# Cross attention and slot stage of a perceiver block in one block, with the first tile's products spread over attention's last steps

**Trace summary.** How to read it: one execution, slowest core, us unless ns; L and a number is a source line. 1 busy time by engine, 2 the same in 40 slices (tenths; PEclk the granted TensorE clock), 3 DMA queues, 4 the chain that set the end, 5 groups by cost and what they waited for, 6 DMA issues and landing times. The chain is left out here.

```text
span 376.5 us, 9337 instructions; the slowest of 8 cores (373.6 to 376.5 us)
## 1 busy us (share of the span) xinstructions
PE 357.6 (95%) x3374; PEld 284.8 (76%) x3374; DVE 281.2 (75%) x645; ACT 207.6 (55%) x595; POOL 170.5 (45%) x247
## 2 busy tenths in 40 slices
PE   5999999999999999878899999999999997999996
PEld 5764544446778777557899999999999886779995
DVE  2486999996885766525788888888888897859564
ACT  1333353246884848403567676666666665566662
POOL 1133575751456969400645464456444455543000
PEclk9988999999999999999999999999999999999999
DMA  6957210009800000008000420050004000000000
GB/s 186 317 184 236 84 45 1 0 1 249 277 18 3 2 3 1 2 0 253 2 2 2 152 104 2 2 175 31 3 2 148 3 2 3 0 2 0 3 28 30
DMA packets 6589, 24.05 MB, mean 64 GB/s; under 512 B 2192, under 2 KB 3984, under 8 KB 5520
## 3 DMA queue, kind: packets, MB, share of 16 engines
q1 hardware_dynamic: 6032, 23.29, 19.3%
q10 hardware_dynamic: 512, 0.16, 0.2%
HBM read 22.93 MB, written 0.52 MB: 62 GB/s over the span
## 5 line engine op out<-in xcount | busy, mean ns | idle before, releaser
L691 ACT ACTIVATE a_weights<-a_score_ps,a_peak 128x257 f32<-128x257 f32 x64 | 29.9, 478 | 18.9 <-DVE a_peak L803 18.9
L1100 POOL TENSOR_TENSOR group_low<-staging,group_high 128x512 fp32r<-128x512 f32 (+1 forms) x18 | 33.0, 1846 | 7.2 <-ACT group_high L1537 7.1
L1085 POOL TENSOR_TENSOR s_prob_z<-s_prob,s_inv_z 128x256 f32<-128x256 f32 x16 | 11.8, 740 | 50.6 <-ACT s_prob L1513 50.6
L1816 DVE RECIPROCAL s_inv_z<-s_s_ps 128x256 f32<-128x256 f32 x16 | 28.1, 1755 | 4.0 <-PE s_s_ps L1375 3.6
L361 PE MATMUL q_big_ps<-q_q_full,staging 128*96 128x512 f32 x64 | 30.9, 606 | 0.0
L72 PE MATMUL s_vg_ps<-group_high,rows_low 128*128 128x256 f32 (+1 forms) x90 | 29.6, 329 | 0.0
L71 PE MATMUL s_vg_ps<-group_low,rows_high 128*128 128x256 f32 (+1 forms) x90 | 29.6, 329 | 0.0
L73 PE MATMUL s_vg_ps<-group_high,rows_high 128*128 128x256 f32 (+1 forms) x90 | 29.6, 329 | 0.0
L417 DVE TENSOR_TENSOR q_crossed<-q_big_ps,sin_q 96x1024 f32<-96x1024 f32 x16 | 19.5, 1217 | 11.6 <-PE q_big_ps L361 11.6
L742 POOL TENSOR_TENSOR a_left_over<-keys,a_weights 128x128 f32<-128x128 f32 x32 | 12.9, 402 | 31.5 <-ACT a_weights L691 30.1
L803 DVE TENSOR_REDUCE a_peak<-a_score_ps 128x2 f32<-128x514 f32 x32 | 22.0, 687 | 3.2 <-PE a_score_ps L587 2.7
(11 more groups left out here) (284 smaller groups left out, 1243.5 us busy)
## 6 DMA issues: line engine op xcount, KB each, us to landing
staging<-in_slot_w SPq DMA_DIRECT2D x4, 2304.0 KB, 11.9
staging<-in_wq SPq DMA_DIRECT2D x4, 512.0 KB, 8.5
fold_w<-in_xwo_t SPq DMA_DIRECT2D x1, 2048.0 KB, 10.2
staging<-in_ffn_a SPq DMA_DIRECT2D x1, 1856.0 KB, 9.8
staging<-in_wkq SPq DMA_DIRECT2D x4, 384.0 KB, 7.9
staging<-in_ffn_b SPq DMA_DIRECT2D x1, 1344.0 KB, 8.1
fold_w<-in_fold SPq DMA_DIRECT2D x1, 1024.0 KB, 11.7
staging<-in_ctx SPq DMA_DIRECT2D x2, 512.0 KB, 14.4
```

The lines of the kernel that those rows point to most:

```text
L691: last = act.activation(weights[u % NW][:, e, 0:L], score_ps[:, j, e, 0:L], ACT.Exp, bias=peak[:, u % NS, e:e + 1], accum_out=total[:, u % ...
L1100: pool.tensor_tensor(low, part_of(staging[m % 2], part), high.bitcast(F32), ALU.subtract).then_inc(low_ready[part], 1)
L1816: dve.reciprocal(inv_z[u % 2][:, :], s_ps[:, 256:256 + GM]).then_inc(s["inv_z_ready"], 1)
```

**Starting point.**

| what | value |
|---|---|
| time, median of 3 runs | 376.79 us (376.52 to 376.80) |
| the profiled execution's own time | 378.45 us |
| its span on the slowest core | 376.5 us |
| spans of the cores | 373.6 to 376.5 us |
| TensorE (PE) busy | 357.6 us, 95% |
| VectorE (DVE) busy | 281.2 us, 75% |
| ScalarE (ACT) busy | 207.6 us, 55% |
| GpSimd (POOL) busy | 170.5 us, 45% |

**Reference program.**

```python
x = x + cross_attention(layernorm(x), ctx_512)     # 16 heads, 257 context rows of 64 columns
x = x + slot_attention(layernorm(x))               # 16 heads: DK 64, DV 128, M 64 slots
x = x + ffn(layernorm(x))                          # 8 experts, 2 chosen, and a shared one

# slot_attention
q, k, v, s = h @ Wq, h @ Wk, h @ Wv, clip(h @ Ws, -32, 32)
z = cumlogsumexp(s)                                # along the rows
ok = causal(q k^T) @ exp(s) / exp(z)               # the two scans, in closed form
p = softmax(ok)
o = causal(p / exp(z) exp(s)^T) @ v
o = o * rsqrt(mean(o^2) + 1e-5) * g_norm_weight * silu(h @ Wg)
return o @ Wo
```

**Modification.** Both stages now return or take functions for each engine and run in one block; the barrier and the clearing of semaphores are gone. Attention's step loop calls `between(b, place)`, through which the slot stage puts in work of its own at steps 16 to 19 (B is 16). The last tile's normalisation, turn and split move from the slot stage to the end of attention, as a step for tile 3 like that of the others; its normalised rows are made on GpSimd, before they were made on VectorE. In the slot stage one counting semaphore stands for the weight parts' six, and the load of the third weight group waits for attention's last unit. The tensors of the slot stage are allocated in another order. Some branches that were never taken are removed.

```diff
@@ attend, tensor
+                between(b, 0)
                 if batch(b - 1) is not None:
                     turn_weights(b - 1)
...
+                between(b, 1)
                 if project_at(b) is not None:
                     project(project_at(b), b)
                 if turn_at(b) is not None and batch(b) is not None:
                     turn_rows(turn_at(b), b)
+            between(B + 3, 0)
+            turn_rows(NT - 1, B + 2)
+            between(B + 3, 1)
@@ attend, scalar
+                between(b, 0)
...
+            between(B + 3, 0)
+            high_rows(NT - 1)
@@ attend, gpsimd: stats_at now gives tile 3 at the last step, for root_of and normal
+            if project_at(b) == NT - 1:
+                return NT - 1
...
+            repeat_rows(NT - 1)
@@ attend, vector
+                between(b, 0)
                 if project_at(b) is not None:
...
+            between(B + 3, 0)
+            low_rows(NT - 1)
-        block = ctx.enter_context(nc.Block())
-        block.sync(sync)
...
@@ slots_and_experts, tensor
+            def between(b, place):
+                if (b, place) == (B, 0):
+                    rows_product(0)
+                if (b, place) == (B + 1, 0):
+                    pe.wait_ge(done["widened"], UNITS)
+                    slots_product(0)
+                if (b, place) == (B + 2, 1):
+                    values_product(0)
+                if (b, place) == (B + 3, 0):
+                    rows_product(1)
+                    gates_product(0)
+                if (b, place) == (B + 3, 1):
+                    first_product(0).then_inc(s["pairs_done"], 1)
+                    sums_product(0)
...
+            before.tensor(pe, between)
+                if at(1) and at(1)[0] > 0:
+                    slots_product(at(1)[0])
+                    values_product(at(1)[0])
                 if at(-3):
                     output(at(-3)[0])
+                if at(3) and at(3)[0] > 2:
+                    rows_product(at(3)[0])
+                if at(1) and at(1)[0] > 0:
+                    sums_product(at(1)[0])
+                    gates_product(at(1)[0])
+                if at(3) and at(3)[0] == 2:
+                    rows_product(2)
@@ slots_and_experts, scalar
+            def between(b, place):
+                if b == B:
+                    keep_product(0)
+                if b == B + 1:
+                    keep_slots(0)
+                if b == B + 2:
+                    keep_values(0)
+                if b == B + 3:
+                    keep_product(1)
@@ slots_and_experts, vector
+            def between(b, place):
+                if b == B + 1:
+                    clip(0)
+                if b == B + 2:
+                    dve.tensor_scalar(mask_exact[:, :], mask[:, :], 1.0, None, ALU.mult).then_inc(s["mask_exact_ready"], 1)
...
+                    low_slots(0)
-            i = NT - 1
-            dve.bn_stats(stats[:, i, :], x_sb[:, i, :]).then_inc(s["row_stats_done"], 1)
...
-            dve.tensor_scalar(rows[:, :], x_sb[:, i, :], moments[:, i, 0:1], rstd[:, i:i + 1], ALU.subtract, ALU.mult).then_inc(s["rows_ready"], 1)
@@ slots_and_experts, sync
+            before.sync(sp)
             for n in range(2, NG):
-                for part in PARTS:
-                    until(sp, low_ready[part], n - 2)
+                if n == 2:
+                    sp.wait_ge(done["widened"], UNITS)
+                else:
+                    sp.wait_ge(low_ready, len(PARTS) * (n - 2))
                 sp.dma_start(staging[n % 2][:, :], w["slot_w"][n]).then_inc(group_loaded[n % 2], 16)
@@ perceiver_block
-            semaphores_end()
```

More of the change, by code:

```diff
@@ L123, in make_queries @@
         ident_loaded, query_tables_loaded, key_tables_loaded = sem("q_ident_loaded"), sem("q_query_tables_loaded"), sem("q_key_tables_loaded")
-        wq_loaded, wkq_loaded = ([sem(f"q_{n}_loaded{k}") for k in range(PIECES)] for n in ("wq", "wkq"))
+        wq_loaded, wkq_loaded = ([sem(f"q_{n}_loaded{k}") for k in range(2)] for n in ("wq", "wkq"))
         raw_loaded = [sem(f"q_raw_loaded{k}") for k in range(3)]
@@ L139, in make_queries @@
         FIRST_PIECES = sum(t + 2 < H - 1 for t in keys_at)
-        def shared(h):
-            return sum(k not in own for k in range(h + 1))
         HQ, PQ = H // 4, NP // 4
@@ L483, in rotate_keys, with attend @@
     pool.tensor_tensor(keys[:, piece, :, :, 0, :], direct, swap, ALU.add).then_inc(s["keys_ready"], 1)
-def attend(nc, sem, w, x_sb, queries, keys, last_key, spare, omap, ident, mask, stats, moments, rstd, minus_half, rows_split, staging, split, e_sb, first):
+CrossStage = namedtuple("CrossStage", ["sync", "scalar", "gpsimd", "tensor", "vector", "done", "group_loaded"])
+def attend(nc, sem, w, rows, norm_w, x_sb, queries, keys, last_key, spare, omap, ident, mask, stats, moments, rstd, minus_half, rows_split, staging, split, e_sb, first):
     NJ = NP // 4
@@ L575, in sync, with tensor @@
             sp.wait_ge(group_loaded[1], 16)
-        def tensor(pe):
+        def tensor(pe, between):
             def score(u):
@@ L680, in tensor, with scalar @@
                     turn_rows(turn_at(b), b)
-        def scalar(act):
+            between(B + 3, 0)
+            turn_rows(NT - 1, B + 2)
+            between(B + 3, 1)
+        def scalar(act, between):
             def weigh(u):
@@ L698, in high_keys, with high_rows @@
                 act.activation(keys_t[b % 2][:, 0, :], turn_ps[:, 0:LT], ACT.Copy).then_inc(s["keys_high_ready"], 1)
+            def high_rows(i):
+                act.wait_ge(s["rows_turned"], i + 1)
+                turned = project_ps.rearrange("p (c r) -> p c r", c=DC)
+                act.activation(rows_split[0][:, :, i, 0:P], turned, ACT.Copy).then_inc(s["rows_high_ready"], 1)
             first.scalar(act)
@@ L720, in scalar @@
                 if turn_at(b) is not None:
[L721 to L724, removed]
+                    high_rows(turn_at(b))
+                between(b, 0)
                 if b == 3:
                     first.last_keys_copied(act)
+            between(B + 3, 0)
+            high_rows(NT - 1)
         def gpsimd(pool):
@@ L796, in gpsimd, with vector @@
                     normal(stats_at(b))
-        def vector(dve):
+            repeat_rows(NT - 1)
+        def vector(dve, between):
             def find_peak(u):
@@ L813, in low_keys, with low_rows @@
                 dve.tensor_tensor(low, turn_ps[:, 0:LT], high.bitcast(F32), ALU.subtract).then_inc(s["keys_low_ready"], 1)
+            def low_rows(i):
+                dve.wait_ge(s["rows_high_ready"], i + 1)
+                turned = project_ps.rearrange("p (c r) -> p c r", c=DC)
+                high, low = (half[:, :, i, 0:P] for half in rows_split)
+                dve.tensor_tensor(low, turned, high.bitcast(F32), ALU.subtract).then_inc(s["rows_low_ready"], 1)
             first.vector(dve)
@@ L858, in vector @@
                 if turn_at(b) is not None:
[L859 to L863, removed]
-        block = ctx.enter_context(nc.Block())
-        block.sync(sync)
[L867 to L870, removed]
+                    low_rows(turn_at(b))
+            between(B + 3, 0)
+            low_rows(NT - 1)
+        return CrossStage(sync=sync, scalar=scalar, gpsimd=gpsimd, tensor=tensor, vector=vector, done=s, group_loaded=group_loaded)
 def group_parts():
@@ L887, in part_of, with slots_and_experts @@
     return ap[:, at:at + chunks * columns].rearrange("p (c n) -> p c n", c=chunks)
-def slots_and_experts(nc, sem, stored, w, out, x_sb, moments, rstd, minus_half, ident, mask, rows_split, staging, split, w1_split, stats, e_sb, rows_t, gelu_x, group0):
+def slots_and_experts(nc, sem, stored, w, out, before, rows, norm_w, x_sb, moments, rstd, minus_half, ident, mask, rows_split, staging, split, w1_split, stats, e_sb, rows_t, gelu_x, group0):
     units = NT * NG
+    UNITS = B * NP // 4
     BS = 2 * S
@@ L945, in slots_and_experts, with split_count @@
         s = {n: sem(f"s_{n}") for n in names}
-        group_loaded = [sem(f"s_group_loaded{n}") for n in range(2)]
-        high_ready, low_ready = ({n: sem(f"s_{n}_{half}_ready") for n in PARTS} for half in ("high", "low"))
+        group_loaded, done = before.group_loaded, before.done
+        loaded = (32, 16)
+        high_ready, low_ready = sem("s_part_high_ready"), sem("s_part_low_ready")
+        def split_count(part, n):
+            return len(PARTS) * (n - 1) + list(PARTS).index(part) + 1
         block = ctx.enter_context(nc.Block())
@@ L1314, in up, with rows_product @@
                 pe.matmul(ends[i], acc_t[:, i // 2, i % 2 * P:(i % 2 + 1) * P], up_w[:, :], start=False, stop=True, skip_group_check=True).then_inc(s["out_done"], 1)
+            def rows_product(u):
+                n, i = divmod(u, NT)
+                part = ("wq", "wk")[i % 2]
+                if u == 0:
+                    pe.wait_ge(done["weighed"], UNITS - 1)
+                    pe.wait_ge(done["widened"], UNITS - 2)
```

(116 more changed lines are left out.)

204 lines of the change are left out of this document (69 added, 135 removed).

**Predicted.** The prediction took TensorE, 95% busy, as the bound, idle mainly at the seam between attention and slot stage. Fillable 6.9 us less 1.9 us returning gives 5.0 us: 376.8 - 5.0 = 371.8 us, range 370.5 to 374.0 us.

**Outcome.** New time over old: 0.9863, so faster.

| | before | after |
|---|---|---|
| time, median of 4 runs each | 376.80 us (376.52 to 377.46) | 371.64 us (371.27 to 371.77) |
| the profiled execution's own time | 378.45 us | 371.64 us |
| its span on the slowest core | 376.5 us | 369.8 us |
| turning of batch 14's weights to the first slot scores (the seam) | 25.19 us | 20.58 us |
| first slot scores to the core's end | 197.8 us | 197.3 us |

The ratio is 0.9863 (95% interval 0.9849 to 0.9878): 5.2 us faster. The profiled spans differ by 6.7 us because the profiled execution of before was 1.7 us above its median. The two last lines of the table don't depend on this, and the experiments are read by them: the seam is 25.17 to 25.19 us on the eight cores of before and 20.55 to 20.59 us on those of after.

A forecast was written before the change was run, and what follows sets the result against it.

The forecast's parts named there:

- the waits that come back: At the seam, new TensorE idle time after the change, 1.9 us, taken off the 6.9 us that can be filled.
- 6.9 us of idle time that can be filled: TensorE's gaps at the seam between cross attention and slot stage, with the block's end, all closed by the change: 6.9 us.
- the 0.79 us gap: TensorE's idle time before attention's last sum, 0.79 us, counted as filled by an inserted product of tile 0.
- the waits for the two copies: In the first slot unit, TensorE's waits for the copies of queries and keys, 0.9 and 0.7 us, counted as removable.
- the gaps of 0.94 and 1.40 us: TensorE's idle time before turning attention's last weights (0.94 us) and before its last projection (1.40 us), counted as filled.
- the last tile's chain leaves TensorE idle for 0.6 us: Behind attention's last projection, a chain of about 3.4 us with key and gate products filling 2.8 us; 0.6 us stay idle.
- 0.6 us for the copies of the turned rows: Ahead of the third query-key product, TensorE waits another 0.6 us for the copies of the turned rows.
- 0.4 us for a wait at the context sum: At the seam, a last TensorE wait for the context sum, 0.4 us, counted among the idle time that comes back.
- 0.3 us for VectorE's longer queue: At the seam, waits caused by VectorE's longer queue, perhaps 0.3 us, counted among the idle time that comes back.
- the block's end at its full 2.1 us: Between attention and slot stage, the change drops the block's end, counted as 2.14 us of the idle time gained.
- behind the first slot scores nothing changes: Behind the seam, unit order is the same and TensorE is the limit, so the 5.0 us gain should reach the end.
- 377.9 us for a fall of the clock to half: Over about 12 us of seam products, closed gaps halve the clock, costing 6 us more; slower by over 0.2%: chance 0.03.

**Why the prediction was right, and which of its terms were off.**

The kernel took 371.6 us, against 371.8 predicted and 376.8 before. The main cause is that TensorE no longer stands still between attention's last steps and the first slot scores. That stretch fell from 25.19 to 20.57 us, 4.6 of the 5.2 us. Put back one after the other, its parts are: the block's end with one clearing of semaphores 1.2 us (20.57 to 21.76), the products in attention's gaps 2.2 us (21.76 to 23.98), and the rest 1.2 us (23.98 to 25.19). The rest wasn't undone by a run; the waits of the trace account for it: 0.89 and 0.70 us for the copies of queries and keys and 0.11 us of the pause are gone, against 0.31 and 0.17 us of new waits. The order of undoing matters: with no block's end in the kernel, filling the gaps is worth 1.5 us (22.09 against 20.57).

The mechanism was right, and that the time came within 0.2 us is partly luck: the prediction had the waits that come back 0.9 us too high, left out 1.3 us that could not be gained in the stretch, and put the 0.5 us behind the stretch at nothing.

- The prediction said that 6.9 us of idle time can be filled. That step was too high by 0.8 us. The block's end, the 0.79 us gap and the waits for the two copies did go, but of the gaps of 0.94 and 1.40 us in attention 0.39 us each stayed, ahead of the inserted product. The kernel before had the same 0.39 us behind a context sum ahead of a projection and a turn, at steps where nothing was awaited, so it could have been subtracted.
- It put nothing for the time between the waits. There the stretch grew by 0.5 us (16.85 to 17.33 us outside the waits): among it are the loads of the last projection, 3.44 us with a product right ahead of them against 3.32 us behind a wait.
- It said that the last tile's chain leaves TensorE idle for 0.6 us. Measured 0.69 us, ended by GpSimd's 1.23 us for the normalised rows. With these rows made on VectorE (0.41 us) the wait was gone and the stretch fell by another 0.7 us to 19.86 us. This step held.
- It said 0.6 us for the copies of the turned rows. Measured 0.31 us. It allowed 0.4 us for a wait at the context sum and 0.3 us for VectorE's longer queue. Neither is there.
- So the returned waits were 1.9 us in the prediction and 1.0 us in the trace, the unfillable 0.8 us and the 0.5 us outside the waits were missing, and the errors partly cancel: 6.9 - 1.0 - 0.8 - 0.5 = 4.6 us, as measured, against 5.0 predicted.
- It counted the block's end at its full 2.1 us. As a term of a sum that is what the trace says, but it is not what removing it alone would bring. With a plain block's end put back (pause 1.31 us) the stretch grew by only 0.47 us, since the last tile's chain goes on beside the pause; with products behind the projection, which hide that chain, a pause cost its whole length (3.0 us for 3.2).
- It said that behind the first slot scores nothing changes. There the kernel gained 0.5 us more (197.8 to 197.3 us to the end). Half of it is in the first slot unit, 7.9 us long before and 7.65 us after (7.64 to 7.67 us in five of the experiments): before, VectorE waited 0.30 us for the tanh of the gate ahead of the chain that TensorE awaits later in the unit (1.17 us before, 0.92 us after); now the gate product stands earlier. That is read from the trace and no run undid it. The earlier load of the third weight group is not the cause: with the load held back it stayed at 197.4 us. With the products behind the projection, or with a plain block's end, it stayed at 197.2 us, so neither is the cause; with clearing and second meeting it was 197.5 us. The other half is spread over the later units; the other placement of tensors and the fewer semaphores were not tried, and its cause stays open.
- It gave 377.9 us for a fall of the clock to half, as 6 us more for about 12 us of products. (371.8 + 6 is 377.8, and products that take 12 us at full clock would take 12 us more at half.) The early slices that it pointed to had a granted clock of 0.81, not 0.5 (22 to 35 us, slowest core). In the changed kernel the granted clock stayed at 1.00 through the stretch. The mechanism is real in this kernel, but on the other side: it takes a longer pause, not a closed one, to bring it about. With a pause of 3.2 us, made by eight clearing instructions behind the block's end, five of eight cores fell to 0.50 and lost 1.3 to 1.5 us.

**What to carry to other kernels.**

At a seam between two stages, sum the idle time of the limiting engine and subtract what it shows even where it awaits nothing. Then look for the chain that runs beside it: a pause that goes on next to a longer chain is worth less than its length, and the next gain is then in the chain, here one instruction moved from GpSimd to VectorE. A block's end made TensorE pause for 1.3 us, with a second meeting and one clearing instruction for 2.0 us and with eight clearing instructions for 3.2 us; behind the last the clock fell too on five of eight cores.

**What the runs showed of the hardware.**

Clearing 61 semaphores in eight ranges took eight GpSimd instructions and made the pause 3.16 us, against 2.03 us for 45 in one range by one instruction and 1.31 us for none and no second meeting.

In the profiled executions TensorE's granted clock stayed at 1.00 behind pauses of 2.14 us (the kernel before) and, on the four cores of the first die, 2.03 us. Behind the pause of 3.16 us it fell to 0.50, that is 1.2 GHz, on five of the eight cores; on one of them, where the pause ended at 168.96 us, it was 0.75 from 169.00 to 171.00 us and 0.50 to 173.40 us. Behind a pause of 3.18 us, with the first tile's products behind the projection, it fell on six of eight, which lost 1.5 us and one of them 2.7 us. The other cores kept 1.00 through the same pause:

```profile
165.80:169.00 3.20, 0.82 (x7) 0.85 (x8) 0.81 (x4) 0.00 (x0) 0.05 (x1) 1.00 0.00 0
169.00:171.00 2.00, 2.00 (x19) 2.00 (x18) 0.00 (x0) 0.60 (x1) 1.74 (x2) 1.00 0.00 0
171.00:173.40 2.40, 2.29 (x31) 1.86 (x30) 1.39 (x5) 0.87 (x2) 0.59 (x3) 1.00 0.00 0
```

These are stretches of a core that kept its clock in the run with eight clearing instructions and the products between attention's steps; its pause ended at 168.15 us. PEclk, the third number from the end, is 1.00 in each. The Trainium skill ("TensorE: Matmul & The Clock Gate", "What's actually happening") says that half speed is the state of rest and that activity lifts it. By that rule the trace agrees on the direction: the clock fell after TensorE had stood, and the work behind brought it back to 1.00 without any other change.

Behind a context sum (eight matmuls into 64 of 128 columns) the next full-width weight load came 0.38 or 0.39 us later at the three products put between attention's steps, and 0.39 us later also in the kernel before at steps where nothing was awaited.
